# VectorE instead of TensorE turns the rows of the expert blocks in a post-LN attention and mixture-of-experts kernel

## The diff under test

`block_x`, four 128x128 transposes on TensorE for each block, is removed. `block_turn` on VectorE does the same by sixteen transposes of 32x128, each from one group of 32 partitions of the row tile to one group of 32 partitions of bank 2; a transpose turns four 32x32 squares. VectorE turns blocks 0 and 1 ahead of the loop and block b+2 at the end of iteration b. Block 1 gets an `RXT` buffer of its own (`RXT1`, in the weight slot of an expert that is loaded later, so that the split of that expert waits for `u3_mm`). The pair weights of eight blocks are computed at once by three instructions, from a separate small load of the rows' last eight columns; the row loads leave these columns out.

```diff
@@ -175,6 +175,11 @@
             return [R[0:rows, at + h * size + k * n:at + h * size + (k + 1) * n] for h in range(2)], rows, n
 
         RXT = view(34816, 2, KD, P)
+        RXT1 = view(WSZ, 2, KD, P)
+
+        def rxt(b):
+            return RXT1 if b == 1 else RXT
+
         RHT = view(35840, 2, HC, P)
         xrows = [R[:, 36864 + ROW * s:36864 + ROW * (s + 1)].bitcast(f32) for s in range(4)]
         tcmp = R[:, 36864:36864 + (MAXB + 1) * NE].rearrange("p (b e) -> p b e", e=NE)
@@ -206,6 +211,12 @@
         def stored_through(t):
 
             return 16 * sum(STAGED[i] == STAGED[t] for i in range(t + 1))
+
+        def w_ext(b, n):
+
+            at = 2 * TOPK * (b % (4 * EARLY))
+            pairs = crow[:, at:at + 2 * TOPK * n].rearrange("p (b c) -> p b c", b=n)
+            return pairs[:, :, 0:TOPK], pairs[:, :, TOPK:2 * TOPK]
 
         yring = [scratch[:, D * s:D * (s + 1)] for s in range(4)]
 
@@ -220,7 +231,7 @@
         iota_b = crow[:, 432:432 + MAXB + 1]
         block_e = small[:, 0, HPAD:HPAD + MAXB + 1]
         block_w = small[:, 1, HPAD:HPAD + MAXB]
-        picked = small[:, 1, HPAD + MAXB + 1:HPAD + MAXB + 1 + TOPK]
+        picked = small[:, 1, HPAD + MAXB + 1:HPAD + MAXB + 1 + EARLY * TOPK].rearrange("p (b k) -> p b k", k=TOPK)
         gwt = GWT[:, :, :].rearrange("p k e -> p (k e)")
         iota_e, iota_j, down_e = gwt[:, 0:NE], gwt[:, NE:2 * NE], gwt[:, 2 * NE:3 * NE]
         bstf = bst[:, :, :].rearrange("p t s -> p (t s)")
...
...
@@ -581,6 +592,7 @@
                     pool.wait_ge(fw_lo, SHP + PIECES)
                 elif e < NWS:
                     pool.wait_ge(o_mm, SHD)
+                    pool.wait_ge(u3_mm, 2)
                 else:
                     freed = pool.value_load(tab[0:1, MAXB + 1 + e - NWS:MAXB + 2 + e - NWS], min_val=1, max_val=MAXB + 1)
                     pool.wait_ge(blk_done, freed)
@@ -847,6 +859,17 @@
             shared_hi(5)
             shared_hi(6)
 
+            def load_weights(b):
+
+                n = min(EARLY, MAXB - b)
+                if b == 0:
+                    act.wait_ge(sh_st[5], 16 * STAGED.count(5))
+                elif b >= 4 * EARLY:
+                    act.wait_ge(w_ok, 3 * (b // EARLY - 3))
+                at = 2 * TOPK * (b % (4 * EARLY))
+                act.dma_start(crow[:, at:at + 2 * TOPK * n].rearrange("p (b c) -> p b c", b=n),
+                              xs_dram[b * P:(b + n) * P, D:ROW].rearrange("(b p) c -> p b c", p=P)).then_inc(w_ld, 16)
+
             def load_block(b):
                 if b == 0:
                     act.wait_ge(tab_ok, 1)
@@ -860,19 +883,23 @@
                     for k in range(1, TOPK):
                         act.wait_ge(sc_st[k], 16 * TILES + 16)
                 if b >= 4:
-                    act.wait_ge(w_ok, b - 3)
-                    act.wait_ge(xr_ps, b - 3)
+                    act.wait_ge(xr_tr, b - 3)
+                if b < MAXB and b % EARLY == 0 and b:
+                    load_weights(b)
                 if b < MAXB:
-                    act.dma_start(xrows[b % 4], xs_dram[b * P:(b + 1) * P, :]).then_inc(xs_ld[b % 4], 16)
+                    act.dma_start(xrows[b % 4][:, 0:D], xs_dram[b * P:(b + 1) * P, 0:D]).then_inc(xs_ld[b % 4], 16)
+                    if b == 1:
+                        load_weights(0)
                 else:
                     j = b - MAXB
                     act.wait_ge(x1_st, 16 * LATE)
                     act.dma_start(xrows[b % 4][:, 0:D], x1_dram[j * P:(j + 1) * P, :]).then_inc(xs_ld[b % 4], 16)
 
             def block_x_hi(b):
-                act.wait_ge(xr_ps, b + 1)
-                act.wait_ge(*((u3_mm, b) if b else (o_mm, SHD - 1)))
-                nc.scalar.activation(RXT[:, 0], tiled(bank(2)), ACT.Copy).then_inc(xr_hi, 1)
+                act.wait_ge(xr_tr, b + 1)
+                if b != 1:
+                    act.wait_ge(*((u3_mm, b) if b else (o_mm, SHD - 1)))
+                nc.scalar.activation(rxt(b)[:, 0], tiled(bank(2)), ACT.Copy).then_inc(xr_hi, 1)
 
             def block_h1(b):
 
@@ -899,7 +926,7 @@
                     act.wait_ge(sh_st[b], 16 * STAGED.count(b))
                 if b >= 2:
                     act.wait_ge(y_st[b % 2], 16 * (b // 2))
-                act.wait_ge(w_ok, b + 1)
+                act.wait_ge(w_ok, 3 * (b // EARLY + 1))
                 nc.scalar.activation(yring[b % 4], bank(4 + 3 * (b % 2)), ACT.Copy, scale=block_w[:, b:b + 1]).then_inc(y_cp, 1)
                 act.wait_ge(y_cp, b + 1)
                 act.dma_start(ys_dram[b * P:(b + 1) * P, :], yring[b % 4]).then_inc(y_st[b % 2], 16)
@@ -914,6 +941,7 @@
             shared_silu(9)
             shared_hi(8)
             block_x_hi(0)
+            block_x_hi(1)
             act.wait_ge(rows_init, 16 * (INIT_COPIES + TOPK + 1))
             def out_root(n):
                 t0, t1 = NORM_GROUPS[n]
@@ -931,7 +959,7 @@
                     block_h1(b)
                 if b:
                     block_h_hi(b - 1)
-                if b + 1 < NBT:
+                if 0 < b < NBT - 1:
                     block_x_hi(b + 1)
                 if b < MAXB:
                     block_silu(b)
@@ -1292,7 +1320,7 @@
 
 
             def block_x_lo(b):
-                lo_part(xr_hi, b + 1, RXT[:, 1], tiled(bank(2)), RXT[:, 0], xr_lo)
+                lo_part(xr_hi, b + 1, rxt(b)[:, 1], tiled(bank(2)), rxt(b)[:, 0], xr_lo)
 
             def block_mul(b):
 
@@ -1304,13 +1332,31 @@
             def block_h_lo(b):
                 lo_part(ht_hi, b + 1, RHT[:, 1], bank(3)[:, 0:HPAD].rearrange("p (c t) -> p c t", c=HC), RHT[:, 0], ht_lo)
 
-            def block_weight(b):
+            def block_turn(b):
 
                 dve.wait_ge(xs_ld[b % 4], 16 * (b // 4 + 1))
-                if b:
-                    dve.wait_ge(w_ok, b)
-                nc.vector.scalar_tensor_tensor(picked, xrows[b % 4][:, D + TOPK:ROW], block_e[:, b:b + 1], xrows[b % 4][:, D:D + TOPK],
-                                               ALU.is_equal, ALU.mult, accum_out=block_w[:, b:b + 1]).then_inc(w_ok, 1)
+                dve.wait_ge(*((xr_lo, b) if b else (h3_ok, SHD - 1)))
+                turned = bank(2).rearrange("p (k a i) -> p a k i", k=KD, a=4)
+                rows = xrows[b % 4][:, 0:D].rearrange("p (k q j) -> p q k j", k=KD, q=4)
+                for a in range(4):
+                    for q in range(4):
+                        ins = nc.vector.transpose(turned[32 * q:32 * (q + 1), a], rows[32 * a:32 * (a + 1), q])
+                ins.then_inc(xr_tr, 1)
+
+            def block_weights(b):
+
+                n = min(EARLY, MAXB - b)
+                steps = 3 * (b // EARLY)
+                dve.wait_ge(w_ld, 16 * (b // EARLY + 1))
+                if steps:
+                    dve.wait_ge(w_ok, steps)
+                ws, ids = w_ext(b, n)
+                expert = block_e[:, b:b + n].unsqueeze(2).to_broadcast([P, n, TOPK])
+                nc.vector.tensor_tensor(picked[:, 0:n], ids, expert, ALU.is_equal).then_inc(w_ok, 1)
+                dve.wait_ge(w_ok, steps + 1)
+                nc.vector.tensor_tensor(picked[:, 0:n], picked[:, 0:n], ws, ALU.mult).then_inc(w_ok, 1)
+                dve.wait_ge(w_ok, steps + 2)
+                nc.vector.tensor_reduce(block_w[:, b:b + n], picked[:, 0:n], AX.X, ALU.add).then_inc(w_ok, 1)
 
             def late_add(j):
 
@@ -1335,9 +1381,12 @@
                 t0, t1 = NORM_GROUPS[n]
                 norm_variance(slice(t0, t1), TILES + t1)
 
+            block_turn(0)
             block_x_lo(0)
-            block_weight(0)
+            block_turn(1)
             evacuate(NBS - 1)
+            block_x_lo(1)
+            block_weights(0)
             for b in range(NBT + 1):
                 if b > MAXB + 1:
                     late_add(b - MAXB - 2)
@@ -1345,10 +1394,12 @@
                     block_h_lo(b - 1)
                 if b < NBT:
                     block_mul(b)
-                if b + 1 < NBT:
+                if 0 < b < NBT - 1:
                     block_x_lo(b + 1)
-                    if b + 1 < MAXB:
-                        block_weight(b + 1)
+                if b < NBT - 2:
+                    block_turn(b + 2)
+                if b + 1 < MAXB and (b + 1) % EARLY == 0:
+                    block_weights(b + 1)
 
                 if b == MAXB:
                     out_stats(0, 4)
@@ -1718,18 +1769,11 @@
             def weights(e, at, size):
                 return R[:, bass.ds(((e + 3) & (NWS - 1)) * WSZ + at, size)]
 
-            def block_x(b):
-
-                pe.wait_ge(xs_ld[b % 4], 16 * (b // 4 + 1))
-                for k in range(KD):
-                    ins = nc.tensor.transpose(bank(2)[:, k * P:(k + 1) * P], xrows[b % 4][:, k * P:(k + 1) * P], ident[:, :])
-                ins.then_inc(xr_ps, 1)
-
             def block_up(b, e, at, bk, pieces, done):
 
                 pe.wait_ge(fw_lo, e * PIECES + (SHP + pieces))
                 for k in range(KD):
```

(9 more changed lines are left out.)

## The computation

```python
def attention(x):                         # x: (2, 1024, 512)
    ...                                   # two softmax passes, the first gives a bias; output (2, 1024, 512)

def ffn(x, gate_w, gate_b, w1_shared, w2_shared, w3_shared, w1_routed, w2_routed, w3_routed):
    TOP_K = 4                             # 16 experts, D = 512, hidden 352
    scores = jax.nn.sigmoid(jnp.einsum('ed,btd->bte', gate_w, x)) + gate_b
    weights, indices = jax.lax.top_k(scores, TOP_K)
    weights = weights / weights.sum(-1, keepdims=True)
    shared_out = jax.nn.silu(x @ w1_shared) * (x @ w3_shared) @ w2_shared
    one_hot = jax.nn.one_hot(indices, n_experts, dtype=x.dtype)
    router_probs = (weights[..., None] * one_hot).sum(-2)
    h1 = jnp.einsum('btd,edc->btec', x, w1_routed)
    h2 = jnp.einsum('btd,edc->btec', x, w3_routed)
    h3 = jax.nn.silu(h1 * h2)
    experts_out = jnp.einsum('btec,ecd->bted', h3, w2_routed)
    routed_out = jnp.einsum('bted,bte->btd', experts_out, router_probs)
    return shared_out + routed_out

x = layernorm(x + attention(x))
x = layernorm(x + ffn(x))
```

## Where the time went without the edit

| what | before |
|---|---|
| median time | 1079.92 us |
| the profiled execution's own time | 1082.5 us |
| its span | 1080.7 us |
| granted TensorE clock, mean | 0.997 |
| TensorE busy (matmul) | 1069.1 us, 99% |
| TensorE weight load busy | 940.0 us, 87% |
| VectorE busy | 452.4 us, 42% |
| ScalarE busy | 382.5 us, 35% |
| GpSimd busy | 600.3 us, 56% |
| VectorE busy from 600 to 650 us | 15.48 of 50 us |
| GpSimd busy from 600 to 650 us | 46.20 of 50 us |

### One profiled run, no edit

The page is one execution under the profiler, slowest core; times in us unless marked ns, Lnnn a source line. Parts: engine busy times, 40 slices in busy tenths (PEclk is TensorE's granted clock), DMA queues, the critical chain, the costliest instruction groups (busy, mean ns, idle before and its releaser), DMA issues.

```text
span 1080.7 us, 17788 instructions
## 1 busy us (share of the span) xinstructions
PE 1069.1 (99%) x5783; PEld 940.0 (87%) x5783; DVE 452.4 (42%) x989; ACT 382.5 (35%) x711; POOL 600.3 (56%) x597
## 2 busy tenths in 40 slices
PE   8999999999999999999999999999999999999997
PEld 7888888888888888788899999999999999999996
DVE  5355443346653345984223332323333333322236
ACT  4234322215333222522333333333333333333335
POOL 4120410013004005457779997999897957988883
PEclk9999999999999999999999999999999999999999
DMA  6210255640006798259965569566655654599997
GB/s 216 90 29 1 90 173 195 221 165 25 1 1 216 273 316 261 79 180 333 327 230 166 172 187 235 167 186 177 183 178 162 186 151 145 153 220 222 218 213 203
DMA packets 92147, 187.59 MB, mean 174 GB/s; under 512 B 12736, under 2 KB 41920, under 8 KB 90912
## 3 DMA queue, kind: packets, MB, share of 16 engines
q10 hardware_dynamic: 27392, 89.26, 24.4%
q1 hardware_dynamic: 48480, 60.23, 18.9%
q0 software_dynamic: 16192, 36.97, 15.0%
HBM read 138.19 MB, written 89.98 MB: 211 GB/s over the span
## 4 chain that ended last, share of the span: by engine, by line
PE 98%; DVE 1%; ACT 0%; DMA 0%; issue 0%; ACTq 0%
PE ps L1379 87%; PE ps L1725 3%; PE ps L1740 2%; PE ps L1385 1%; PE ps L1555 1%; PE ps L1521 1%; DMA acc<-_attn_hidden_states_dram 0%; DVE bst L1325 0%; DVE R L974 0%; PE ps L1432 0%; PE ps L1489 0%; PE ps L1425 0%; PE ps L1604 0%; ACT L884 0%; ACT R L875 0%
## 5 line engine op out<-in xcount | busy, mean ns | idle before, releaser
L1379 PE MATMUL ps<-R 128*128 (+3 forms) x4719 | 1006.6, 367 | 2.7 <-DVE R L974 2.5
L1379 PEld LDWEIGHTS ps<-R 128*128 128x128 f32 (+1 forms) x4719 | 820.0, 188 | 115.8 <-issue 6.0
L974 DVE TENSOR_TENSOR R<-ps,R 128x512 fp32r<-128x512 f32 (+1 forms) x290 | 186.9, 650 | 428.6 <-ACT R L893 263.9
L530 POOL TENSOR_TENSOR R<-raw,R 128x352 fp32r<-128x352 f32 (+2 forms) x176 | 183.0, 1040 | 13.8
L491 POOL TENSOR_TENSOR R<-raw,ones 128x512 fp32r<-128x512 f32 x27 | 31.2, 1156 | 263.7 <-PE ps L1379 214.4
L528 POOL TENSOR_TENSOR R<-raw,ones 128x352 fp32r<-128x352 f32 (+2 forms) x176 | 153.4, 872 | 38.5 <-PE ps L1379 21.1
L610 POOL DMA_INDIRECT acc<-expert_rows_dram,pos x64 | 99.6, 1556 | 19.7 <-issue 18.0
L625 ACT ACTIVATE R<-ps 128x512 fp32r<-128x512 f32 x124 | 70.3, 597 | 92.4 <-PE ps L1555 46.2
L875 ACT ACTIVATE R<-ps 128x512 fp32r<-128x512 f32 x83 | 49.8, 600 | 148.6 <-PE ps L1725 148.6
L903 ACT ACTIVATE scratch<-ps,small 128x512 f32<-128x512 f32 x79 | 54.5, 690 | 99.0 <-PE ps L1379 83.8
L575 POOL DMA_INDIRECT sorted_tokens_dram<-acc,pos x64 | 64.6, 1010 | 40.7 <-DVE pos L1228 21.5
(11 more groups left out here) (150 smaller groups left out, 528.7 us busy)
## 6 DMA issues: line engine op xcount, KB each, us to landing
raw<-in_L_ffn_w_routed_dram SPq DMA_DIRECT2D x128, 176.0 KB, 2.5
R<-sorted_tokens_dram ACTq DMA_DIRECT2D x79, 260.0 KB, 3.1
sorted_tokens_dram<-_attn_hidden_states_dram ACTq DMA_DIRECT2D x5, 4095.0 KB, 14.6
expert_rows_dram<-scratch ACTq DMA_DIRECT2D x79, 256.0 KB, 3.7
raw<-in_L_ffn_w_routed_dram SPq DMA_DIRECT2D x32, 256.0 KB, 3.2
acc<-_attn_hidden_states_dram SPq DMA_DIRECT2D x23, 256.0 KB, 4.5
raw<-in_L_attn_c_attn_w_dram SPq DMA_DIRECT2D x17, 256.0 KB, 5.7
out_dram<-acc SPq DMA_DIRECT2D x16, 256.0 KB, 2.7
```

Of the source, the lines that this page charges most:

```text
L530: nc.gpsimd.tensor_tensor(lo, src, hi.bitcast(f32), ALU.subtract).then_inc(fw_lo, 1)
L974: nc.vector.tensor_tensor(dst, src, hi.bitcast(f32), ALU.subtract).then_inc(done, 1)
L1379: ins = nc.tensor.matmul(dst, lhs(a), rhs(b_), start=first and i == 0, stop=last and i == 2)
```

## Timing with the edit

New time over old: 1.0672, so slower.

The changed kernel takes 1153.43 us (median; 1151.82 to 1154.36) against 1080.38 us for the kernel before in the same comparison. The ratio is 1.0672, with a 95% interval of 1.0652 to 1.0691: slower by 6.7%, 73 us.

A forecast was written before the change was run, and what follows sets the result against it. The prediction took VectorE, working strictly in order, to set the period at 6.8 instead of 6.70 us a block. Its sum was 1080 + 8 (steady blocks) + 6 (last blocks) = 1094 us, range 1062 to 1130.

The forecast's parts named there:

- a longer steady period: Expert stage: VectorE sets 6.8 instead of 6.70 us a block, about +8 us over 80 blocks.
- TensorE gives back about 0.49 us a block when its transposes go: Expert stage: removing four turns leaves TensorE about 6.2 us a block; alone, some 40 us back over 83 blocks.
- VectorE, with the turns on top of its own work, becomes the bound: Expert stage: VectorE needs 6.8 us a block, with the split of h behind sixteen transposes; slower had chance 0.67.
- The price of a transpose: VectorE's turn of a block: 283 to 342 ns each, 4.5 to 5.5 us for sixteen, middle 5.0 us.
- The prediction's way to a faster kernel: Expert stage: 283 ns a transpose, period 6.45 us, 20 us less over 80 blocks, 1066 us; faster had chance 0.28.
- The start of the stage: First blocks of the expert stage: the prediction gave them no term of their own.
- The pair weights: VectorE in the expert stage: their cost taken as nearly gone, with no term in the sum.
- The last blocks: Two of the last blocks: four row statistics of 0.69 us join a transpose burst, no longer hidden under TensorE, about +6 us.
- the least favourable price in the prediction: Expert stage: a transpose at the upper bound, 342 ns, gives 7.24 us a block and 1129 us.

## Afterwards

### Why the prediction was wrong

The prediction was slower at 1094 us, in a range of 1062 to 1130 us. The kernel is slower, but it takes 1153 us.

**The main cause.** VectorE does sixteen transposes of 32x128 for each block, and each of them lasts 323 ns and starts 336 ns after the one before: 5.37 us. With the split of h, the product and the split of x that it did already, it needs 7.11 us a block with no gap, and TensorE, which needs about 6.28 us without its transposes and needed 6.70 us with them, waits for it. With the same squares turned by four 128x128 instructions (the movement between partition groups left out) the burst took 0.91 us, the period fell to 6.28 us and the kernel to 1060 us; with the pair-weight part alone it took 1086 us. So the turns' price on VectorE makes the loss, and the weight part by itself about 4 us of it. The turns without the weight part were not run.

**The step that failed.** The prediction multiplied a longer steady period by the blocks and put the start of the stage and the weight steps at nothing. With the measured period in place of the forecast one, its sum would have been 1080 + 33 + 6 = 1119 us, still in its range. What lay outside was 19 us at the start, 9 us with the weight steps and 4 us more than forecast in the last blocks.

**TensorE gives back about 0.49 us a block when its transposes go: near.** The run with four wide transposes had 6.28 us a block where about 6.2 us was forecast, so 0.42 us.

**VectorE, with the turns on top of its own work, becomes the bound: right.** Its idle time ahead of the split of h fell from 208.8 us in 430 us of the kernel before to 2.8 us in 500 us. Putting that split ahead of the last three transposes, so that TensorE got it earlier, made the kernel slower (1175 us) and not faster: VectorE's amount of work sets the period, and TensorE's wait for that split does not.

**The price of a transpose: in its range, but above the middle.** The sum took 5.0 us for sixteen, 0.31 us each, from bounds of 283 to 342 ns. It measured 336 ns from start to start. That makes the period 7.11 us, not 6.8, and the steady loss 0.41 instead of 0.1 us a block: 33 us instead of 8. (The prediction's way to a faster kernel priced a transpose at 283 ns and had a period of 6.45 us; its four terms, 0.60 + 0.69, 4.5 and 0.56 us, add up to 6.35 us. The measured price rules out either.) What the rows of before could not show is that the price depends on the neighbours. In a run that kept input and output group for four transposes in a row, sixteen took 3.66 us: an instruction that changed no group started 0.19 to 0.24 us after the one before, ahead of that one's end, and one that changed a group started 0.01 us behind it. In a full turn of 128x128, sixteen pairs of input and output group are all different, so every instruction changes one, in whatever order: the two orders tried, output group changing at each or input group changing at each, took 5.36 to 5.37 us. The Trainium skill, "VectorE: DVE Perf Modes", section "Two Vector instructions with no wait between them", has the rule: an instruction is held until every earlier one has finished if the group of 32 partitions at which its input or output starts differs from that of the last access to the same memory. By that rule, the trace agrees: 0.336 us from start to start where all are held, 0.193 us for the third and fourth of four that are not. The Trainium skill, "VectorE: DVE Perf Modes", section "The three transpose paths", has 311 ns for one of 128x128 in bf16; in fp32 into PSUM one of 128x128 lasted 295 ns here in the mean, and one of 32x128 lasted 323 ns.

**The start of the stage: missing from the sum, 19 us.** The sum priced steady blocks only. But the turn of the first block lies open in the chain (5.37 us on VectorE in place of about 0.6 us on TensorE), that of the second stands ahead of the copies that TensorE waits for, and the turns of three early blocks wait 3.0 to 3.3 us each for a row load, because the turn moved one iteration ahead and the load did not. TensorE's pauses there also lowered its granted clock, to 0.57 between 535 and 540 us. Two parts of the 19 us belong to the weight part: 2.1 us that the first split of x came later in the run with that part alone, where ScalarE waited for the first weight load's buffer, and 2.9 us for the weight step at block 10. In the run with four wide transposes this whole loss shrank to about 2.6 us (2.05 us ahead at block 11, where eleven blocks at 6.28 instead of 6.70 us would make 4.6 us), although the turns of three early blocks waited 11.2 us there for their row loads. So most of the 19 us goes with the length of the bursts.

**The pair weights: taken as nearly gone, 9 us from block 11 to block 81.** Done for eight blocks at once they are cheap in number, but the three instructions stand together ahead of the split of h, on an engine with no slack. One such step took 1.36 us; two of them made TensorE wait 1.9 to 2.4 us, after which the granted clock fell and 21 matmuls took 5.8 instead of 4.3 us. With the weight part alone and TensorE's turns kept, the same steps cost nothing in the steady blocks.

**The last blocks: 10 us instead of 6.** The mechanism was right, a burst ahead of the statistics. But ScalarE's square root waits for them too, 10.47 us instead of 2.41, and the next block's first operation on ScalarE stands behind the root. The run with four wide transposes lost about as much there, 9.7 us, for another reason: its statistics waited for the gather of the expert rows, and in the changed kernel the four run without a gap.

The terms as measured are 33 + 19 + 9 + 10 = 71 us; the spans differ by 71.9 us. Even the least favourable price in the prediction ended at 1129 us, since it carried no term for the start or for the weight steps. How much of the 19 us is the load wait, the open turn and the clock, each by itself, was not taken apart.

### What to carry to other kernels

A move of work from a full engine to one that is 42% busy is to be priced in the stage, by the period of each engine: here 1.77 + 5.37 = 7.1 us on the receiver against 6.70 us on the giver, so the receiver becomes the new bound. Sixteen small vector instructions that each change their partition group each wait for the one before to end. Look for a layout in which few wide ones do it: four wide ones took 0.91 us where sixteen narrow ones took 5.37 us, though those four left out the movement between groups and so were no full turn. And price the first and last blocks apart from the steady ones: beyond the longer period they cost as much again (19 + 10 us, some 5 us of it by the weight part) as the longer period did in seventy steady blocks (29 us).

### What the runs showed of the hardware

- A VectorE transpose of 32 partitions costs as much as one of 128: 323 ns for 32x128 with a change of group, about 0.33 us for the first of four of 128x128; with the group kept, about 0.27 to 0.29 us for the others of four, whether of 32x128 or of 128x128. Turning from one partition group to another costs nothing extra over turning inside a group (3.66 us for sixteen either way).
- Neighbouring VectorE instructions overlap when their groups stay the same: for 128 columns of fp32, 0.193 us from start to start (0.235 us for the second of four) against 0.336 us where every one changes its group. One that changed its group started 0.01 us after the end of the one before, in either kind of burst. The overlap shows with other operations too: the split of h (0.56 us) was followed by the product after 0.48 us, and by a transpose of another group only after 0.59 us.
- Waits of 0.6 us in every block left TensorE's granted clock at 1.00. Around single waits of 1.94, 2.40, 4.39 and 5.60 us it fell to the lower level (stretches of 5 us read 0.50 to 0.87), and the 21 matmuls behind them took 5.8 to 6.9 us instead of 4.3 us. A wait of 2.87 us ahead of the matmuls at 526.58 us left the clock at 1.00: twelve took 2.19 us, as in an undisturbed period.
